# Feed-forward units re-laid: value bursts of eight, q and k projected two units ahead, normalisation on GpSimd, node outputs a step later on VectorE

**Profiler page.** The page is one execution under the profiler, slowest core; times in us unless marked ns, Lnnn a source line. Parts: engine busy times, 40 slices in busy tenths (PEclk is TensorE's granted clock), DMA queues, the critical chain, the costliest instruction groups (busy, mean ns, idle before and its releaser), DMA issues.

```text
span 3760.6 us, 68909 instructions
## 1 busy us (share of the span) xinstructions
PE 3428.2 (91%) x18626; PEld 1308.2 (35%) x18626; DVE 2715.8 (72%) x5047; ACT 2365.8 (63%) x5043; POOL 1283.4 (34%) x1577
## 2 busy tenths in 40 slices
PE   6769999999999999958888867999999999999994
PEld 4423333333333333315555542333333333333331
DVE  4557888888888888816666646788888888888872
ACT  2326677767776777735666643677676766777662
POOL 3143333333333333203434443333333333333324
PEclk9879999999999999976787877999999999999997
DMA  3144444445444544410000014444544455445432
GB/s 112 53 94 116 116 112 108 113 118 114 109 112 119 115 109 111 98 57 1 21 16 21 10 32 101 110 109 112 120 114 109 110 118 117 109 108 120 118 92 64
DMA packets 257400, 349.17 MB, mean 93 GB/s; under 512 B 63594, under 2 KB 208254, under 8 KB 238590
## 3 DMA queue, kind: packets, MB, share of 16 engines
q1 hardware_dynamic: 257278, 347.68, 38.6%
HBM read 222.28 MB, written 89.33 MB: 83 GB/s over the span
## 4 chain that ended last, share of the span: by engine, by line
PE 67%; DMA 10%; POOL 8%; issue 6%; DVE 4%; ACT 3%; SPq 2%; POOLq 0%; DVEq 0%; ACTq 0%
PE bank L884 16%; PE bank L902 16%; PE bank L907 15%; DMA arena<-parts_between 5%; DMA parts_between<-kparts 4%; PE bank L840 2%; PE bank L862 2%; PE bank L932 2%; PE bank L864 2%; PE bank L963 2%; PE bank L853 2%; ACT nodes L1152 2%; PE bank L845 1%; POOL kparts L653 1%; POOL qh L651 1%
## 5 line engine op out<-in xcount | busy, mean ns | idle before, releaser
L1328 DVE TENSOR_REDUCE negm<-bank 128x1 f32<-128x512 f32 x3072 | 1956.3, 682 | 553.6 <-PE bank L902 551.5
L1108 ACT ACTIVATE pt<-bank 128x512 f32<-128x512 f32 x3072 | 1674.7, 596 | 644.2 <-PE bank L907 641.9
L902 PE MATMUL bank<-arena 96*128 96x512 bf16 x3072 | 1188.2, 388 | 71.5 <-DMA arena<-parts_between 66.1
L907 PE MATMUL bank<-arena 99*128 99x512 bf16 x3072 | 1175.8, 384 | 18.6 <-ACT pt L1108 7.3
L884 PE MATMUL bank<-pt,va 128*32 128x512 f32 x6144 | 830.5, 609 | 0.0
L902 PEld LDWEIGHTS bank<-arena 96*128 96x128 bf16 x3072 | 299.4, 98 | 1024.4 <-DVE negm L1328 771.8
L907 PEld LDWEIGHTS bank<-arena 99*128 99x128 bf16 x3072 | 298.6, 98 | 528.2 <-ACT pt L1108 372.7
L635 POOL TENSOR_TENSOR mparts<-negm,unit 128x32 bf16<-128x32 f32 x96 | 23.1, 241 | 1054.8 <-DVE negm L1328 1054.8
L649 POOL TENSOR_TENSOR qparts<-qh,unit 128x512 bf16<-128x512 f32 x96 | 99.9, 1041 | 697.0 <-ACT qh L1117 681.1
L694 POOL TENSOR_TENSOR nodes<-nodes,rcb 128x512 f32<-128x512 f32 x128 | 133.3, 1041 | 336.4 <-DVE rcb L1403 319.0
L1152 ACT ACTIVATE nodes<-nodes,nmb 128x160 f32<-128x160 f32 x512 | 211.5, 416 | 33.3 <-DVE nmb L1395 31.1
(11 more groups left out here) (168 smaller groups left out, 3470.3 us busy)
## 6 DMA issues: line engine op xcount, KB each, us to landing
arena<-parts_between SPq DMA_DIRECT2D x192, 384.0 KB, 4.6
arena<-parts_between SPq DMA_DIRECT2D x192, 256.0 KB, 4.6
parts_between<-qparts SPq DMA_DIRECT2D x96, 384.0 KB, 2.5
parts_between<-kparts SPq DMA_DIRECT2D x96, 384.0 KB, 4.6
xv<-nodes SPq DMA_DIRECT2D x102, 256.0 KB, 2.4
arena<-parts_between SPq DMA_DIRECT2D x192, 128.0 KB, 5.1
rcp_rows<-reciprocals_between SPq DMA_DIRECT2D x768, 32.0 KB, 1.8
wqk<-projections SPq DMA_DIRECT2D x96, 129.0 KB, 4.6
```

The costliest lines, as they stand in the source:

```text
L902: mm(s_ring[((r * H + h) * C + c) % S_BANKS][:, :], stack_q[r][0:ROWS, h, c * P:(c + 1) * P], stack_k[r][0:ROWS, h, :], start=True, stop=T ...
L907: mm(t_ring[c % T_BANKS][:, :], stack_k[tr_][0:ROWS + PARTS, th, c * P:(c + 1) * P], stack_q[tr_][0:ROWS + PARTS, th, :], start=True, stop ...
L1108: nc.scalar.activation(pt[:, keep(c, tr_, th), :], t_ring[c % T_BANKS][:, :], ACT.Exp, scale=float(DH) ** -0.5).then_inc(exp_done, 1)
L1328: nc.vector.tensor_reduce(out=negm[:, r, c, h:h + 1], in_=s_ring[((r * H + h) * C + c) % S_BANKS][:, :], op=ALU.max, axis=AX.X, negate=Tru ...
```

**Starting point.**

- median of 3 runs: 3755.62 us (3753.6 to 3755.93)
- profiled execution, span: 3760.6 us
- TensorE (PE) busy: 3428.2 us, 91%
- VectorE (DVE) busy: 2715.8 us, 72%
- ScalarE (ACT) busy: 2365.8 us, 63%
- GpSimd (POOL) busy: 1283.4 us, 34%
- 1100 to 1500 us, inside the first feed-forward stage: PE 396.46, DVE 324.58, ACT 280.75, POOL 136.27 us busy of 400; granted TensorE clock 1.00
- VectorE normalisation, o_high times reciprocals (L1335): 96 times, mean 1391 ns
- chain that ended last: PE 67%, DMA 10%, POOL 8%

**Task.**

```python
x = x + attn_a(layernorm(x), k, v, scale_factor, dropout_p)
x = x + ffn(layernorm(x), ...)
x = x + attn_b(layernorm(x), ...)
x = x + ffn(layernorm(x), ...)

def ffn(inputs, ew, act_w, We, be, Wq, Wk, Wv, Wo, ln_g, ln_b):   # 6 nodes, D = 128, H = 8, dh = 16
    nodes = {-1: inputs}
    lind = 0
    for c in range(6):
        nsrc = min(c + 1, 5)
        snode = c - nsrc
        eq, ek, ev = lind + nsrc - 1, lind, lind + nsrc // 2
        q = ew[c, 0] * (nodes[c - 1] @ We[eq] + be[eq])
        k = ew[c, 1] * (nodes[snode] @ We[ek] + be[ek])
        v = ew[c, 2] * (nodes[snode + nsrc // 2] @ We[ev] + be[ev])
        qh, kh, vh = heads(q @ Wq[c]), heads(k @ Wk[c]), heads(v @ Wv[c])
        attn = softmax(qh @ kh.T / sqrt(16))
        nodes[c] = act_w[c] * ((attn @ vh) @ Wo[c]) + q
        lind += nsrc
    return layernorm_gb(nodes[5], ln_g, ln_b)
```

**Modification.**

- Value matmuls run in four bursts of eight per step (odd heads) in place of eight bursts of four: chunks 0 and 1 of a newer pair of heads, chunks 2 and 3 of the pair before it. The buffers for exponentiated scores go from rings of 2, 3, 4, 4 to 3, 3, 4, 4.
- Query and key projections are made two units ahead instead of one; each part is stored in the step in which it is split, and the stacks are loaded in the step after.
- Projections, maxima and node outputs stand after chunk 1 of a head instead of after chunk 3: node at head 0, maxima at 1, q at 2, k at 4, v at 6. ScalarE's copies of q, k and the output banks stand at heads 3, 5, 3 and 7.
- The three normalisation operations go from VectorE to GpSimd, between the splits of q and k.
- The node's output is made a step later (unit v - 4), and its bias is added by VectorE instead of ScalarE.
- The pipeline has one more step at either end.

```diff
 RING = 3
-T_LAG, PV_LAG = 11, 12
-BURSTS = UNITS * H + C - 1
-PT_RING = (2, 3, 4, 4)
-PT_AT = (0, 2, 5, 9)
+T_LAG, PAIR_LAG = 11, 13
+BURSTS = UNITS * H // 2 + 1
+PT_RING = (3, 3, 4, 4)
+PT_AT = (0, 3, 6, 10)
 S_BANKS, T_BANKS = 3, 2
-FIRST = 4
-LOOPS = (UNITS - 2 - FIRST) // RING
+AHEAD, BEHIND = 2, 4
+FIRST = BEHIND
+LOOPS = (UNITS - AHEAD - FIRST) // RING
...
-            for v in range(-1, FIRST):
+            for v in range(-AHEAD, FIRST):
...
                     sp.dma_start(wv[:, :], weights(wjd, c)[..., QK:JW]).then_inc(ld_v, 16)
+                    sp.wait_ge(q_parts_st, 16 * (UNITS * f + u + 1))
+                    sp.wait_ge(k_parts_st, 16 * (UNITS * f + u + 1))
                     sp.dma_start(xv[:, :], node_at((c + 1) // 2 * B + b)).then_inc(ld_v, 16)
...
-                def move_parts(u, r, i):
+                def store_parts(u, r, i):
+                    split, parts, stored = ((q_split, qparts, q_parts_st), (k_split, kparts, k_parts_st))[i]
+                    sp.wait_ge(split, UNITS * f + u + 1)
+                    sp.dma_start(pd[r, i].rearrange("t d s -> d t s"), parts[:, :, :]).then_inc(stored, 16)
+
+                def load_stacks(u, r):
                     U = UNITS * f + u
-                    split, parts, stack, runs = ((q_split, qparts, stack_q[r], part_runs(Q_PARTS)),
-                                                 (k_split, kparts, stack_k[r], part_runs(K_PARTS)))[i]
-                    sp.wait_ge(split, U + 1)
-                    sp.dma_start(pd[r, i].rearrange("t d s -> d t s"), parts[:, :, :]).then_inc(parts_st, 16)
-                    if i == 0:
-                        at_least(sp, t_full, C * H * (U - RING + 1))
-                    sp.wait_ge(parts_st, 16 * (2 * U + i + 1))
-                    for at_part, part, n in runs:
-                        sp.dma_start(stack[at_part * DH:(at_part + n) * DH, :, :],
-                                     pd[r, i, part:part + n].rearrange("t (e h) s -> (t e) h s", h=H)).then_inc(stack_in, 16)
...
+                    at_least(sp, o_norm, U)
...
                     if live(v - 3):
                         load_sums(v - 3)
+                    if live(v + 2):
+                        load_qk(v + 2)
                     if live(v + 1):
                         load_v(v + 1)
                     if live(v - 1):
                         move_maxima(v - 1, (r - 1) % RING)
                     if live(v - 3):
+                        load_e(v - 3)
                         store_reciprocals(v - 3)
                         load_reciprocals(v - 3)
                     if live(v + 1):
-                        move_parts(v + 1, (r + 1) % RING, 0)
+                        load_stacks(v + 1, (r + 1) % RING)
                     if live(v + 2):
-                        load_qk(v + 2)
-                    if live(v + 1):
-                        move_parts(v + 1, (r + 1) % RING, 1)
+                        store_parts(v + 2, (r + 2) % RING, 0)
+                        store_parts(v + 2, (r + 2) % RING, 1)
                     if live(v - 2):
-                        load_e(v - 2)
                         store_sums(v - 2, (r - 2) % RING)
...
-                    if live(v + 1):
-                        U = UNITS * f + v + 1
+                    def split(src, parts, full, done, stored, i):
+                        U = UNITS * f + v + AHEAD
                         n = count(v, "p")
-                        for src, parts, full, done, i in ((qh[:, :], qparts, qh_out, q_split, 0), (kh[:, :], kparts, kh_out, k_split, 1)):
-                            pool.wait_ge(full, U + 1)
-                            at_least(pool, parts_st, 16 * (2 * U - 1 + i))
-                            nc.gpsimd.tensor_tensor(parts[:, 0, :], src, unit_s, ALU.mult).then_inc(pool_own, 1)
-                            pool.wait_ge(pool_own, n + 3 * i + 1)
-                            nc.gpsimd.tensor_tensor(src, src, parts[:, 0, :], ALU.subtract).then_inc(pool_own, 1)
-                            pool.wait_ge(pool_own, n + 3 * i + 2)
-                            nc.gpsimd.tensor_tensor(parts[:, 1, :], src, unit_s, ALU.mult).then_inc(pool_own, 1)
-                            pool.wait_ge(pool_own, n + 3 * i + 3)
-                            nc.gpsimd.tensor_tensor(parts[:, 2, :], src, parts[:, 1, :], ALU.subtract).then_inc(done, 1)
+                        pool.wait_ge(full, U + 1)
+                        at_least(pool, stored, 16 * U)
+                        nc.gpsimd.tensor_tensor(parts[:, 0, :], src, unit_s, ALU.mult).then_inc(pool_own, 1)
+                        pool.wait_ge(pool_own, n + 3 * i + 1)
+                        nc.gpsimd.tensor_tensor(src, src, parts[:, 0, :], ALU.subtract).then_inc(pool_own, 1)
+                        pool.wait_ge(pool_own, n + 3 * i + 2)
+                        nc.gpsimd.tensor_tensor(parts[:, 1, :], src, unit_s, ALU.mult).then_inc(pool_own, 1)
+                        pool.wait_ge(pool_own, n + 3 * i + 3)
+                        nc.gpsimd.tensor_tensor(parts[:, 2, :], src, parts[:, 1, :], ALU.subtract).then_inc(done, 1)
+
+                    if live(v + AHEAD):
+                        split(qh[:, :], qparts, qh_out, q_split, q_parts_st, 0)
+                    if live(v - 3):
+                        U = UNITS * f + v - 3
+                        pool.wait_ge(rcp_in, 16 * H * (U + 1))
+                        nc.gpsimd.tensor_tensor(o_low[:, r, :], o_low[:, r, :], rcp_rows[:, 0, :], ALU.mult).then_inc(o_scaled, 1)
+                        nc.gpsimd.tensor_tensor(o_high[:, :], o_high[:, :], rcp_rows[:, 1, :], ALU.mult).then_inc(o_scaled, 1)
+                        pool.wait_ge(o_scaled, 2 * (U + 1))
+                        nc.gpsimd.tensor_tensor(o_low[:, r, :], o_low[:, r, :], o_high[:, :], ALU.add).then_inc(o_norm, 1)
+                    if live(v + AHEAD):
+                        split(kh[:, :], kparts, kh_out, k_split, k_parts_st, 1)
...
                 def project_q(u):
                     U = UNITS * f + u
-                    at_least(pe, v_out, U)
-                    at_least(pe, m_out, UNITS * f + capped(u, -1))
+                    at_least(pe, v_out, UNITS * f + capped(u, -1))
+                    at_least(pe, m_out, UNITS * f + capped(u, -2))
                     if isinstance(u, int) and u < B:
                         pe.wait_ge(node_st, 16 * (B * f + (u + 1 if u < FIRST else B)))
                     pe.wait_ge(ld_qk, 16 * (U + 1))
@@ -846,8 +861,8 @@
 
                 def project_v(u):
                     U = UNITS * f + u
-                    at_least(pe, nd_out, UNITS * f + capped(u, -3))
-                    pe.wait_ge(kh_out, U + 1)
+                    at_least(pe, m_out, UNITS * f + capped(u, -1))
+                    pe.wait_ge(kh_out, UNITS * f + capped(u, 2))
                     pe.wait_ge(ld_v, 32 * (U + 1))
                     for c in range(C):
                         last = mm(misc[:, c * P:(c + 1) * P], xv[:, c * P:(c + 1) * P], wv[:, :], start=True, stop=True)
@@ -855,7 +870,7 @@
 
                 def node(u, r):
                     U = UNITS * f + u
-                    pe.wait_ge(kh_out, UNITS * f + capped(u, 5))
+                    pe.wait_ge(v_out, UNITS * f + capped(u, 5))
                     pe.wait_ge(m_out, UNITS * f + capped(u, 3))
...
                 def values(v, r, h):
 
+                    newer, older = back(v, h, PAIR_LAG, r), back(v, h, PAIR_LAG + 2, r)
+                    if live(newer[0]):
+                        U, ph = UNITS * f + newer[0], newer[1]
+                        if ph % QUAD == 0:
+                            at_least(pe, o_out, 2 * U + ph // QUAD - 1)
+                        if ph == 0:
+                            pe.wait_ge(v_out, U + 1)
+                        pe.wait_ge(exp_done, C * (U * H + ph + 1) + 2)
+                    elif live(older[0]):
+                        pe.wait_ge(exp_done, C * ((UNITS * f + older[0]) * H + older[1] + 2))
                     last = None
-                    for i in range(C):
-                        pu, ph, pr = back(v, h, PV_LAG + i, r)
-                        if not live(pu):
-                            continue
-                        U = UNITS * f + pu
-                        if i == 0:
-                            if ph % QUAD == 0:
-                                at_least(pe, o_out, 2 * U + ph // QUAD - 1)
-                            if ph == 0:
-                                pe.wait_ge(v_out, U + 1)
-                            pe.wait_ge(exp_done, C * (U * H + ph) + 1)
-                        elif not isinstance(v, int):
-                            pass
-                        elif not live(back(v, h, PV_LAG, r)[0]):
-                            pe.wait_ge(exp_done, C * (U * H + ph) + i + 1)
-                        last = mm(o_bank[ph // QUAD][ph % QUAD * VW:(ph % QUAD + 1) * VW, :], va[:, pr, i, ph % QUAD, ph // QUAD * DH:ph // QUAD * DH + VW],
```

(166 more changed lines are left out.)

6 lines of the change are left out of this document (2 added, 4 removed).

**Outcome.** The edit cost 1.7% of the run time.

The changed kernel takes 3818.78 us (median; 3816.48 to 3827.83) against 3755.77 us before: ratio 1.017, 95% interval 1.0154 to 1.0187. It is 63 us slower; 53 us faster was forecast. The profiled execution spans 3815.7 us, with a mean granted clock of 0.941 (0.934 before) and 1.00 inside the stages in both, so the clock is not the cause.

What follows compares the result with a forecast made beforehand. TensorE was taken to set the pace in the feed-forward stages, 2782 of 3756 us. Terms of -1.0, -0.5 and +0.9 us a unit gave -58 us for 96 units, about 5 returned at the ends: 3703 us, range 3645 to 3775.

Steps and rivals of the forecast that it cites:

- forecast of -0.6 us a unit: Sum per feed-forward unit: -1.0 us from joined bursts, -0.5 from late score matmuls, +0.9 from longer runs; -58 us for 96 units.
- TensorE sets the pace, and the moved work is off the path.: Feed-forward stages: TensorE takes 28.98 us a unit; GpSimd's three normalisation operations fit into its 11.2 us idle per unit.
- Joining the bursts saves 1.0 us a unit.: Value matmuls: half as many bursts, so four turns' entry and drain go, 4 x 0.25 = 1.0 us a unit.
- Runs of four pairs give 0.9 us back.: Two transposed banks cost 0.23 us per unbroken run; all eight runs unbroken instead of about four, 0.9 us a unit more.
- VectorE's relief removes about 0.5 us of late score matmuls.: Score matmuls held up by VectorE's normalisation, about 0.5 us a unit, are no longer late once that work moves.
- One more pipeline step at the ends of the stages costs about 5 us.: Ends of both stages: the added pipeline step gives back about 5 us of the gain.
- The way to the other side: Later sums and a tighter reciprocal, GpSimd, maxima circle add 1.5 us wait a unit, net +0.9; slower by over 0.2%: 0.16.

**Why the prediction was wrong.**

The prediction was 3703 us with a range of 3645 to 3775 us; 3819 us were measured. The main cause of the slowdown: TensorE works through a fixed order of pairs (a score matmul and a transposed one), and the new order sets the other pieces (the bursts, one of them with the maxima right in front of it, the projections and the node) four pairs apart. In runs of that length it waits for the two transposed banks and starts q and the node late, VectorE's new addition holds up a score matmul, and this takes more than the joined bursts save. A unit went from 28.98 to 29.95 us: +1.1 us of transposed matmuls waiting for ScalarE, +0.44 us of score matmuls waiting for VectorE, +0.6 us of late and longer projections and node matmuls, -0.9 us for the bursts, -0.24 us for the maxima. Against the forecast of -0.6 us a unit that is 1.6 us too much: 0.94 us from the late score matmuls, 0.6 us from projections and node, 0.2 us from the longer runs, less 0.14 us that bursts and maxima saved beyond the forecast 1.0. Undone one at a time: with the projections moved two pairs earlier the kernel took 3760.34 us, with each burst cut in two again 3775.92 us, and with VectorE's addition one place later 3783.36 us, against 3818.78 us. Against the kernel before measured beside each of them (3766.94, 3760.75, 3760.75 and, beside the changed kernel, 3755.77 us) their effects are 70, 47 and 40 us, each uncertain by 8 to 11 us. The first alone brings the kernel level with the one before (ratio 0.9984, 0.9969 to 0.9999), the other two do not, and they overlap: the second and the third both remove the late score matmul behind the node. No run puts them together.

- **"TensorE sets the pace, and the moved work is off the path."** Right. VectorE, ScalarE and GpSimd are busy 66, 61 and 42% of the span after the change, and matmuls wait for GpSimd's normalisation for 16.2 us in the whole run, all in front of the node's second matmul; before, they waited 22.5 us there for VectorE's. One of its operations takes 1.27 us where VectorE took 0.67 to 1.46, and its idle time before the maxima only fell from 11.2 to 3.0 us a unit. By the Trainium skill, page "GPSIMD Engine Reference", section "4.1 Engine selection", an elementwise operation with two inputs is about twice as slow there as on VectorE; the o_low product agrees (1269 against 682 ns), the o_high product does not (1282 against 1456 ns). VectorE's o_high product ran while GpSimd was at work on k; GpSimd's k split that began beside VectorE's o_low product took 1463 ns, and takes 1041 ns now that VectorE has no such products.
- **"Joining the bursts saves 1.0 us a unit."** Right in size: eight matmuls hold the queue 1.85 us where two bursts held it 2 x 1.00, and 0.9 us a unit is the sum. But taken with what it brought about it was a loss of 47 us: with each burst of the changed kernel cut in two again, 0.9 us a unit went to the four more entries, 0.8 us of transposed matmuls waiting and 0.58 us of late score matmuls went away.
- **"Runs of four pairs give 0.9 us back."** The mechanism was right and the size nearly so: 1.1 us. A break, be it burst or projection, lets ScalarE free both banks; there were 13 a unit and now eight. The term was short by a count: before, five of the eight runs between bursts were broken, by maxima, q, k, v and node, so three and not four were whole, and 5 x 0.23 = 1.15 us is close to what was measured. With half of each exponential left out, a run of four pairs took 1.76 us instead of 2.01, and the changed kernel fell to 3656.31 us, while the kernel before with the same cut stayed at 3752.64 us. There the waits were fewer (0.7 us a unit), and late score matmuls waiting for VectorE took their place.
- **"VectorE's relief removes about 0.5 us of late score matmuls."** This step failed, with the sign turned, and it is the largest miss of the sum. Behind a transposed matmul there was only 0.17 us a unit of it to remove. The normalisation went, but the node's addition came, in a worse place: VectorE waits there 1.92 us for the node's matmuls, then works 0.75 us, and only then turns to the row maxima whose banks TensorE needs. Score matmuls are now late by 0.6 us a unit. Behind one more row maximum the addition costs 40 us less.
- **The missing term.** The sum had nothing for where the projections stand. Before, q, k and v stood two pairs behind a burst and started 0.22 us after the matmul ahead of them. Four pairs behind it, q starts 0.58 us after it, and q and k take 0.96 us instead of 0.86 (k and v still start on time). Half exponentials did not change this (0.57 us), nor did shorter bursts (0.58 us); the place alone did: with two pairs again between burst and projection q started after 0.22 us, and the kernel took 70 us less. The cause is in the trace: two register instructions of q's line, which run ahead of its weight load on TensorE's queue, end 1.18 us before its first matmul when two pairs lie between it and a burst, and 0.06 us before it when there are four. By the Trainium skill, page "TensorE: Matmul & The Clock Gate", section "Architectural detail: the array is 16× 32×32, not 1× 128×128", TensorE's queue is a partial reorder window that can pull weight loads ahead of matmuls in flight. The trace agrees: with two pairs q's weight load begins 0.22 us before its first matmul, which takes 0.59 us; with four it begins 0.01 us before it, and the matmul takes 0.69 us, which is the extra 0.1 us of a projection.
- **"One more pipeline step at the ends of the stages costs about 5 us."** Wrong in sign too: the second unit of lead took away waits of 6.48 and 3.86 us for the stacks in the first steps of a stage. The units lost 93 us and the kernel 63, so the ends gained about 30.
- **The way to the other side** named a circle of reciprocal, GpSimd and maxima, at 3845 us. It had net +0.9 us a unit, and +0.97 us was measured, but that is chance: between 900 and 1300 us no matmul waits for the maxima's way through device memory or for GpSimd.

**What to carry to other kernels.**

In a hand-ordered TensorE stream, long matmul bursts and projections are also the pauses in which the engines behind a two-bank ring catch up: before joining bursts, count the pauses, not only the entries saved. Put what needs a result from TensorE on another engine behind the work that frees TensorE's banks, and keep projections with waits and register instructions of their own close behind a burst. These rules rest on this one kernel.

**What had not been expected of the hardware.**

The same projection, with the same waits in the code, starts 0.22 us after the matmul ahead of it when two pairs lie between it and a burst, and 0.58 us when there are four; and it takes 0.86 or 0.96 us. The difference lies in how far ahead of its matmul its register instructions have run (1.18 or 0.06 us), which the totals of waits do not show. Cutting ScalarE's exponential to half its columns was worth 169 us to one order of the matmuls and 0.2 points, some 7 us, to the other, at the same work.
